# Norm of a later batch in one piece, bias by transposes, and new places for parts of each group

**Profile.** How to read it: one execution, slowest core, us unless ns; L and a number is a source line. 1 busy time by engine, 2 the same in 40 slices (tenths; PEclk the granted TensorE clock), 3 DMA queues, 4 the chain that set the end, 5 groups by cost and what they waited for, 6 DMA issues and landing times.

```text
span 4088.5 us, 45450 instructions
## 1 busy us (share of the span) xinstructions
PE 3345.1 (82%) x13712; PEld 2012.9 (49%) x13712; DVE 3628.7 (89%) x4313; ACT 2462.3 (60%) x3680; POOL 3592.1 (88%) x1756
## 2 busy tenths in 40 slices
PE   6878888878878888788888888888787887887777
PEld 2444454454554545545445454545455455454444
DVE  5989989988989889899899899989998898999896
ACT  4666656656656566566565665666665665655653
POOL 5989899898898888888898988989989889889996
PEclk8888888888989889898888888889898898988888
DMA  5445454554555555545545455555555555555453
GB/s 190 157 160 162 164 170 155 173 168 155 178 163 160 168 161 170 166 156 171 166 162 173 159 162 171 167 164 158 171 165 162 164 166 174 155 169 162 153 167 113
DMA packets 362790, 669.53 MB, mean 164 GB/s; under 512 B 40721, under 2 KB 41105, under 8 KB 361266
## 3 DMA queue, kind: packets, MB, share of 16 engines
q1 hardware_dynamic: 362546, 666.63, 50.4%
HBM read 648.64 MB, written 17.83 MB: 163 GB/s over the span
## 4 chain that ended last, share of the span: by engine, by line
PE 38%; DVE 20%; POOL 19%; issue 15%; DMA 4%; ACT 2%; SPq 0%; DVEq 0%; POOLq 0%; ACTq 0%
PE yt L331 10%; DVE src L732 10%; POOL dbu L652 10%; PE pf L366 8%; PE px L473 7%; PE pb L425 6%; POOL hp L659 5%; POOL ug L683 4%; DVE chd L741 4%; DVE ug L771 2%; DMA b_rep<-bc_dram 2%; DVE hp L732 2%; PE pf L389 2%; PE yt L402 2%; DMA c_rep<-bc_dram 1%
## 5 line engine op out<-in xcount | busy, mean ns | idle before, releaser
L652 POOL TENSOR_TENSOR dbu<-ug,b_rep 128x1024 f32<-128x1024 f32 x1024 | 2407.8, 2363 | 360.3 <-DVE hp L732 215.3
L509 ACT ACTIVATE src<-delta,a_sb 128x512 f32<-128x512 f32 x2048 | 1374.3, 688 | 1232.1 <-DVE chd L741 1092.2
L732 DVE TENSOR_TENSOR_SCAN src<-src,dbu 128x512 f32<-128x512 f32 x1408 | 1648.5, 1213 | 277.1 <-POOL dbu L652 188.9
L331 PEld LDWEIGHTS yt<-ident,chd 128*128 128x128 f32 x5632 | 788.3, 164 | 622.1 <-issue 386.6
L331 PE MATMUL yt<-ident,chd 128*128 128x128 f32 x5632 | 943.9, 315 | 172.9 <-DVE chd L741 172.9
L741 DVE TENSOR_TENSOR chd<-src,c_rep 128x512 f32<-128x512 f32 x1408 | 907.2, 674 | 0.0
L659 POOL TENSOR_TENSOR hp<-hp,c_rep 128x1024 f32<-128x1024 f32 x320 | 755.8, 2362 | 0.0
L732 DVE TENSOR_TENSOR_SCAN hp<-src,dbu 128x512 f32<-128x512 f32 x640 | 745.0, 1204 | 1.7 <-ACT src L509 1.4
L366 PE MATMUL pf<-xnt,w_xt 128*128 128x512 f32 x984 | 542.7, 670 | 46.4 <-issue 28.5
L331 PE MATMUL yt<-ident,hp 128*128 128x128 f32 x2560 | 408.8, 312 | 209.3 <-POOL hp L659 209.0
L331 PEld LDWEIGHTS yt<-ident,hp 128*128 128x128 f32 x2560 | 344.4, 161 | 391.9 <-POOL hp L659 272.0
(11 more groups left out here) (82 smaller groups left out, 2390.2 us busy)
## 6 DMA issues: line engine op xcount, KB each, us to landing
b_rep<-bc_dram SPq DMA_DIRECT2D x1024, 256.0 KB, 3.8
c_rep<-bc_dram SPq DMA_DIRECT2D x1024, 256.0 KB, 3.9
w_xt<-in_w_in SPq DMA_DIRECT2D x128, 256.0 KB, 3.9
w_zt<-in_w_in SPq DMA_DIRECT2D x128, 256.0 KB, 4.8
side<-in_x SPq DMA_DIRECT2D x96, 256.0 KB, 4.6
out<-side SPq DMA_DIRECT2D x64, 256.0 KB, 3.9
yts<-in_x SPq DMA_DIRECT2D x32, 256.0 KB, 4.0
ug<-in_factors SPq DMA_DIRECT2D x4, 1024.0 KB, 10.1
```

Source lines behind the costliest of these rows:

```text
L331: mm = e.matmul(yt[i][:, j, :], data[:, m % 3, i, j * P:(j + 1) * P], ident[:, :], is_transpose=True, start=False, stop=k % NS == NS - 1 a ...
L509: e.activation(src[q % 3][:, :], delta[:, tile % 4, :], ACT.Exp, bias=0.0, scale=a).then_inc(n_decay, 1)
L652: e.tensor_tensor(dbu[:, k % 3, :, :], ug[:, s:s + PAIR, :], b_rep[k % 3][:, None, :].broadcast_to([P, PAIR, TOK]), ALU.mult).then_inc(n_d ...
L732: e.tensor_tensor_scan(to, src[q % 3][:, :], dbu[:, k % 3, i, :], 0.0, ALU.mult, ALU.add).then_inc(n_scan, 1)
```

**Timings so far.**

| | us |
|---|---|
| time, median of 3 runs | 4082.96 |
| the profiled execution's own time | 4090.27 |
| its span in the profile | 4088.5 |
| TensorE matmul busy | 3345.1 (82%) |
| ScalarE busy | 2462.3 (60%) |
| `px<-wdt_sb` L460 (bias matmul), mean of one record | 0.640, x128 records |
| `yt<-ident,hp` L331 (transpose of 128x128), mean of one record | 0.312 |
| `stats<-side` L748 (statistics of the norm), mean of one | 0.669, x32 |
| `stats<-yts` L748, mean of one | 0.683, x32 |

**Reference program.**

```python
xn = layernorm(x)                                  # (16, 512, 512), eps 1e-5
xz = einsum('bld,ed->bel', xn, W_in);  u, z = split(xz, 2, axis=1)
u = silu(causal_conv4(u, conv_w) + conv_b)
dt_r, B, C = split(einsum('bdl,ed->ble', u, W_x), [32, 48], axis=-1)
delta = softplus(einsum('blr,dr->bdl', dt_r, W_dt) + dt_bias)
A = -exp(A_log)
# for every token t:
#   state = state * exp(delta_t * A) + (delta_t * u_t) * B_t ;  y_t = sum_n state * C_t
y = (y + D * u) * silu(z)
s = (y.T @ H) @ W_out.T                            # H: Hadamard matrix / sqrt(1024)
g = silu(einsum('btd,rde->bte', xn, factors) / sqrt(8) + ffn_bias)
out = x + s * g
```

**Patch.** The times in the tables of `norm_at`, `x_at`, `taps_at`, `z_at`, `ffn_at`, `dt_at`, `out_at` and `y_back_at` are set anew, most of them by a few tenths of a step. The norm has buffers of four for its small results, and one power and one shift for all four tiles of 128 tokens; its input goes to `sp` and `du` rather than `side` and `yts`. The gate's bias enters its sum by four transposes of a broadcast column. The products with C keep their states; TensorE adds VectorE's a quarter of a step later, and the load of `c_rep` is asked for two steps ahead, not four. The sum with the residual moves to the next group, `sz` has five buffers and `gf` seven.

```diff
 def norm_at(b, j):
-    return (-96 if b == 0 else -72 if b == 1 else -89.4) + .65 * j
+    return (-96 if b == 0 else -24 - PERIOD if b == 1 else 38.5 - 2 * PERIOD) + .5 * j
+NORM_LOAD = (-8.5, -8.5, -5.6, -5.9)
+NORM_STAT = (-5, -5.1, -3.9, -4)
+NORM_APPLY = (-1.4, -1.3, .1, .3)
 def x_at(b, i):
     if b == 0:
         return -88 + 8 * i
     if b == 1:
-        return (1.25, 7.75, 10, 17.25, 23.75, 26, 33.25, 39.5)[i] - PERIOD
-    return (-6 + (i + 1) // 2) * NS + (1.25 if i % 2 else 9.25 if i == 0 else 8)
+        return (.65, 8.9, 10.7, 16.65, 24.9, 26.7, 32.65, 40.47)[i] - PERIOD
+    return (-6 + (i + 1) // 2) * NS + (4.7 if i == 1 else .65 if i % 2 else 9.25 if i == 0 else 8.9)
...
-XP = -17
+XP = -14.2
 def dt_at(i):
-    return (i // PAIR - 1) * NS + (6.5, 7.25)[i % PAIR]
+    return (i // PAIR - 1) * NS + (7.7, 8.4)[i % PAIR]
 def out_at(j):
-    return PERIOD + j * NS + 4.25
+    return PERIOD + j * NS + 4.6
 def y_back_at(i):
-    return (i // PAIR + 1) * NS + (1.75, 2.6)[i % PAIR]
+    return (i // PAIR + 1) * NS + (2.2, 3)[i % PAIR]
...
-        x_in = [side[1][:, :], side[0][:, :], yts[:, 0, :, :].rearrange("p a b -> p (a b)"),
-                yts[:, 1, :, :].rearrange("p a b -> p (a b)")]
+        x_in = [sp[0][:, :], sp[1][:, :], du[:, 0, :], du[:, 1, :]]
...
-                        if now == slot(x_at(b, i) + .4 * k):
+                        if now == slot(x_at(b, i) + .25 * k):
...
+                                for c in range(KT):
+                                    e.matmul(px[:, c * P:(c + 1) * P], fb[:, c:c + 1].broadcast_to([P, P]), ident[:, :],
+                                             is_transpose=True, start=c == 0, stop=False, skip_group_check=True)
-                            else:
-                                e.matmul(px[:, :], ones, bias_sb, start=False, stop=True).then_inc(n_ffn.sem, 1)
...
-                if part in (8, 10) and 0 <= step - 1 < STEPS and not pooled(step - 1):
-                    accumulate(step - 1, part // 2 - 4)
+                if part in (12, 14) and 0 <= step - 1 < STEPS and not pooled(step - 1):
+                    accumulate(step - 1, part // 2 - 6)
...
             def norm(b, now):
-                for j in range(TT):
-                    if now == slot(norm_at(b, j) - 1.5):
-                        e.wait_ge(n_stat.sem, n_stat.upto(b, 3 * j + 3))
-                        if b > 0 or j >= 2:
-                            e.wait_ge(n_norm.sem, n_norm.upto(b, max(j - 1, 0)))
-                        e.tensor_tensor(rs[:, j % 2, 0:1], mv[:, j % 2, 1:2], power[:, :], ALU.pow).then_inc(n_rstd.sem, 1)
+                if now == slot(norm_at(b, 0) - 2):
+                    e.wait_ge(n_stat.sem, n_stat.upto(b, 3 * TT))
+                    if b == 0:
+                        e.wait_ge(p_power, 1)
+                    else:
+                        e.wait_ge(n_norm.sem, n_norm.upto(b, 0))
+                    e.tensor_tensor(rs[:, :, 0:1], mv[:, :, 1:2], power[:, :, :], ALU.pow).then_inc(n_rstd.sem, 1)
...
                 for j in range(TT):
-                    if now == slot(out_at(j) + 4.25):
+                    if now == slot(out_at(j) + 14.6):
                         e.wait_ge(n_o.sem, n_o.upto(b, j + 1))
...
-                    if now == slot(y_back_at(i) + 1):
+                    if now == slot(y_back_at(i) + 1.15):
...
                 if part == 4 and 0 <= step + 5 < STEPS:
                     load_b(step + 5)
-                if part == 12 and 0 <= step + 4 < STEPS:
-                    load_c(step + 4)
+                if part == 2 and 0 <= step + 2 < STEPS:
+                    load_c(step + 2)
```

More of the change, by code:

```diff
@@ L28 @@
 UG = 26
-SZ = 6
-GF = 6
+SZ = 5
+GF = 7
 LOADS = 7
@@ L64, in taps_at @@
     if b == 1 and i in (1, 4, 7):
-        return x_at(b, i) + 2.25
-    return (x_at(b, i) // NS) * NS + (5.625 if x_at(b, i) % NS < 4 else 14.5)
+        return x_at(b, i) + 1.5
+    return (x_at(b, i) // NS) * NS + (5.6 if x_at(b, i) % NS < 4 else 6.4 if x_at(b, i) % NS < 6 else 14.6)
 def x_silu_at(b, i):
@@ L79, in z_at @@
     if b == 0 and i < 4:
-        return (-5, -3, 2.75, 3)[i]
-    return (i // PAIR - 1) * NS + 2.875 if i % 2 else (i // PAIR - 2) * NS + 9.625
+        return (-5, -3, 3, 3.5)[i]
+    return (i // PAIR - 1) * NS + 3.2 if i % 2 else (i // PAIR - 2) * NS + 9.9
 def z_silu_at(b, i):
@@ L91, in ffn_at @@
     if b == 0:
-        return (11.25, NS + 3.75, NS + 11.25, 2 * NS + 3.75)[j]
-    return (j - 2) * NS + 11.25
+        return (11.2, NS + 4.4, NS + 11.2, 2 * NS + 4.4)[j]
+    return (j - 2) * NS + 11.2
 def ffn_silu_at(b, j):
@@ L137, in dves, with sz_slot @@
     return k - pools(k)
+def sz_slot(p, i):
+    return 3 + p % 2 if i % 2 else p % 3
 def ffns(q):
@@ L172, in program @@
         wx_sb = sb("wx_sb", [P, DT, NX])
-        wdt_sb = sb("wdt_sb", [RANK + 1, DI])
+        wdt_sb = sb("wdt_sb", [RANK, DI])
         wc_sb = sb("wc_sb", [P, DT, DM])
@@ L179, in program @@
         ch = sb("ch", [P, 3, DT])
-        bias_sb = wdt_sb[RANK:RANK + 1, 0:DM]
-        ones = wdt_sb[RANK:RANK + 1, DM:DM + P]
+        fb = sb("fb", [P, KT])
         ug = sb("ug", [P, UG, TOK])
@@ L204, in program @@
         sp = [sb(f"sp{i}", [P, TOK]) for i in range(2)]
[L205 to L208, removed]
+        stats = sb("stats", [P, TT, 6])
+        mv = sb("mv", [P, TT, 2])
+        rs = sb("rs", [P, TT, 2])
+        power = sb("power", [P, TT, 1])
         had = hp[:, 0, 0, 0:P]
-        x_in = [side[1][:, :], side[0][:, :], yts[:, 0, :, :].rearrange("p a b -> p (a b)"),
-                yts[:, 1, :, :].rearrange("p a b -> p (a b)")]
+        x_in = [sp[0][:, :], sp[1][:, :], du[:, 0, :], du[:, 1, :]]
         src = [ps(f"src{i}", [P, TOK]) for i in range(3)]
@@ L232, in program @@
         n_stat = count("n_stat", 3 * TT)
-        n_rstd = count("n_rstd", TT)
-        n_shift = count("n_shift", TT)
+        n_rstd = count("n_rstd", 1)
+        n_shift = count("n_shift", 1)
         n_norm = count("n_norm", TT)
@@ L280, in program @@
         p_act = sem("p_act")
-        p_dve = sem("p_dve")
+        p_power = sem("p_power")
         p_h = sem("p_h")
@@ L287, in program @@
         f_part.append(chd[:, 0:2, :, :].rearrange("p a b c -> p (a b) c"))
-        fold_b = [b_rep[0], b_rep[1], c_rep[0], c_rep[1], c_rep[2], c_rep[3], sp[0], sp[1]]
+        fold_b = [t[:, :] for t in b_rep[:2] + c_rep] + [t[:, :, :].rearrange("p a b -> p (a b)") for t in w_zt]
         def ring(b, i):
@@ L371, in front @@
                 for i in range(DT):
-                    if now == slot(XP + .2 * i):
+                    if now == slot(XP + .4 * (i // 2)):
                         if i == 0:
@@ L395, in back @@
                     t, p = i // PAIR, i % PAIR
-                    if now == slot(t * NS + (1.25, 1.3)[p]):
+                    if now == slot(t * NS + (1.6, 1.65)[p]):
                         e.wait_ge(n_du.sem, n_du.upto(b, i + 1))
@@ L442, in back @@
                 for j in range(TT):
-                    for k in range(KT + 1):
+                    for k in range(KT):
                         if now == slot(ffn_at(b, j) + .4 * k):
@@ L455, in back @@
                                         e.wait_ge(n_o.sem, q - GROUPS + 1)
-                            if k < KT:
-                                e.matmul(px[:, :], xnt[b % 2][:, k, j * P:(j + 1) * P], f_sb[:, k, :],
-                                         start=k == 0, stop=False)
-                            else:
-                                e.matmul(px[:, :], ones, bias_sb, start=False, stop=True).then_inc(n_ffn.sem, 1)
+                                for c in range(KT):
+                                    e.matmul(px[:, c * P:(c + 1) * P], fb[:, c:c + 1].broadcast_to([P, P]), ident[:, :],
+                                             is_transpose=True, start=c == 0, stop=False, skip_group_check=True)
+                            mm = e.matmul(px[:, :], xnt[b % 2][:, k, j * P:(j + 1) * P], f_sb[:, k, :],
+                                          start=False, stop=k == KT - 1, skip_group_check=True)
+                            if k == KT - 1:
+                                mm.then_inc(n_ffn.sem, 1)
                 for j in range(TT):
                     for i in range(DT):
-                        if now == slot(out_at(j) + .4 * i):
+                        if now == slot(out_at(j) + .38 * i):
                             if i == 0:
@@ L512, in norm @@
                 for j in range(TT):
[L513 to L517, removed]
+                    if now == slot(norm_at(b, 0) + NORM_APPLY[j]):
+                        e.wait_ge(n_shift.sem, n_shift.upto(b, 1))
+                        e.activation(x_in[j], x_in[j], ACT.Identity, bias=rs[:, j, 1:2],
+                                     scale=rs[:, j, 0:1]).then_inc(n_norm.sem, 1)
+                    if now == slot(norm_at(b, j) + .4):
                         e.wait_ge(n_xturn.sem, n_xturn.upto(b, j + 1))
@@ L548, in front @@
```

(75 more changed lines are left out.)

31 lines of the change are left out of this document (11 added, 20 removed).

**Effect.** The kernel now needs 0.7% more time.

The changed kernel takes 4113.57 us (median of four runs, 4113.44 to 4114.08) against 4084.74 us before (four runs, 4078.68 to 4091.88). The ratio is 1.007, with a 95% interval of 1.0053 to 1.0088.

A forecast was written before the change was run, and what follows sets the result against it. The prediction took VectorE and GpSimd together to bound the scan. Its terms, 39 + 20 + 10 - 10 - 10 = 49 us, took 4083 to 4034 us, with a range of 3965 to 4092.

The forecast's parts named there:

- VectorE and GpSimd bound the scan: Whole scan: VectorE busy 3628.7 and GpSimd 3592.1 of 4088.5 us; an edit of the order can win VectorE's 11% idle time.
- New waits of the new order: Anywhere in the new order: waits of its own may open, charged at 10 us.
- The norm of the later batches: Group carrying a later batch's norm: about 4.7 us extra, 14 times; half to two thirds comes back, about 39 us.
- Y's way back: VectorE's 80.6 us wait for TensorE's transposes into px: the product stands 0.6 of a step later, giving a quarter, 20 us.
- The sync queue: Early c_rep loads wait for GpSimd's product with C, b_rep loads behind them; GpSimd idles 17.1 us, so 10 us gained.
- The bias: Gate's bias matmul of about 0.6 us becomes four transposes of about 0.3, 64 times: 35 to 40 us on TensorE, 10 charged.
- The way to the other side: Group boundaries: copies, transposes and products start 0.35 to 0.6 step later; at 0.5 us each and little norm gain, about 4100 us.

**Why the prediction was wrong.**

It forecast 4034 us, in a range of 3965 to 4092, faster; measured are 4113.57 us, slower by 0.7%. The main cause is the place of one small operation: ScalarE's first convolution tap, now 1.3 steps behind the start of its projection on TensorE and no longer 1.9. It stands ahead of exps that VectorE's scans need, and waits there for TensorE. The changed kernel with that distance put back to 1.9, for the tiles projected in the second half of a group, took 3962.5 us: the place costs 151 us, and without it the change makes the kernel 3.1% faster (ratio 0.9691, interval 0.9676 to 0.9705). A second place, VectorE's product of y and the gate, costs 101 us when it alone is put back; how the two add up was not measured.

- *VectorE and GpSimd bound the scan, and gains come from VectorE's idle time.* Right. VectorE's busy time hardly moved (3628.7 to 3616.9 us), and all differences are waits.
- *New waits of the new order: 10 us.* This is the step that failed: one place alone costs 151. They were charged without reading one place of the order. The change sets 1.3 for 1.9 beside a projection that took 3.67 us in the profile of before, about one step, and starts it 0.9 of a step later. VectorE's waits for exp went from 85.0 to 258.1 us. The Trainium skill, "Perfetto Trace Analysis", section "Optimization Strategy", says to look at the gaps of the engine that binds and at which semaphore ends them; here that leads to ScalarE's exp, and the cause was one further step back, a wait of 2.15 us of ScalarE for TensorE.
- *The norm of the later batches costs 4.7 us each time, and 39 us come back.* The gain is not shown. The group with the norm and the one after it took 127.2 us before and 130.6 after, but the tap's stalls lie in the same groups. With the tap put back the group with the norm took 61.7 us against 67.5 before; how much of that is the norm's was not separated. How the norm costs VectorE anything was not asked. The longest wait of VectorE in the old norm's group is again a stall by the tap: it waited 7.24 us for a projection, an exp stood behind it, and a scan waited 4.19 us for that exp (kernel before, batch 8):

```profile
2263.86 0.78 ACT L557 ACTIVATE ug<-pf,ch,cw 128x512 f32<-128x512 f32 x1 [7.24 <-PE pf L366]
...
2265.25 1.23 DVE L732 TENSOR_TENSOR_SCAN src<-src,dbu 128x512 f32<-128x512 f32 x1 [4.19 <-ACT src L509]
```

The norm acts through it: TensorE had waited 2.00, 2.20 and 1.05 us for the norm's copies right ahead of that projection, and came late to it. The forecast also left out that moving the norm has a price at the start. The norm of batch 1 went ahead of batch 0's projection to delta, B and C, and the first scan came 14.7 us later. In the old kernel this alone moved it from 93.8 to 106.8 us (and the time by a ratio of 1.0024); put back in the changed kernel it came at 95.9 us and the time fell by 10 us.

- *Y's way back gives 20 us.* VectorE's wait did fall, from 80.6 to 3.2 us. But the product only changed places with a scan, and TensorE, whose next transposes need the bank, now waited 219.0 us for it, against 21.6 before. With the product of the first tile ahead of the scan of step 3 again the changed kernel took 4013.0 us, 101 us less. The forecast took an engine's wait away and didn't ask whom the later product holds up.
- *The sync queue gives 10 us.* Wrong. With only the loads of `c_rep` asked for later, the old kernel took 4094.3 us against 4088.3 (ratio 1.0016), though GpSimd's 17.1 us of waits for `b_rep` were gone.
- *The bias costs 10 us, 35 to 40 us on TensorE.* Wrong in sign. The records of the new transposes sum to 38.4 us, those of the old bias matmul to 71.7. Two durations were misread. The old matmul has two records of 0.64 us, not one, and held TensorE for 1.05 us. A transpose has a record of 0.27 us, but in a row they start 0.11 us apart, so that four of them took 0.44 us. What the new bias is worth in the kernel's time was not measured alone.
- *The way to the other side: each group's boundary pays 0.5 us, since copies, transposes and products start later, and the time is about 4100 us.* Near in number, but not the mechanism that was measured. VectorE's wait at that boundary fell; the later product cost time at steps 3 and 11, by way of TensorE.
- *Left out altogether:* the largest wait of VectorE before, 188.9 us for GpSimd's product with B. The change moves two products of delta and u behind it. That move alone made the old kernel take 3946.8 us (ratio 0.9643, interval 0.9627 to 0.9659). A reader of the profile should begin with the largest wait of the engine that binds, and ask what the diff does to it.

So the change has parts that gain over 3%, and places that take it back, the tap's above all: the twelve batches 2 to 13 took 2990.1 us before and after. What is left is the later first scan (14.7 us), batch 0 (20.6 us more), batch 1 (2.5) and the end (1.5), less 15.7 us in batches 14 and 15, whose steps have fewer projections: together 23.6, as the spans (23.5) say up to rounding. Of batch 0's loss, 8 us go with the tap and 0.7 us with the norm of batch 1; the other 12 were not traced to one part.

**What to carry to other kernels.**

In a kernel of in-order engines, put an operation that waits for a slow producer behind everything that the binding engine needs next, not ahead of it: the same 2 us of ScalarE's waiting cost VectorE 2.12 us in one place and 0.86 us when the operation stood 0.6 of a step later. When a diff shifts many places, check for each pair of producer and consumer how the distance changes, in steps and against the producer's duration, and look first at the binding engine's largest wait. And a move that costs nothing in the steady state may stand on the critical path of the first batch.

**What the runs showed of the hardware.**

TensorE's granted clock fell soon after a stretch in which it was made to wait, so that a projection that must be quick was slow. Windows of the changed kernel (stretch, its length, busy time of TensorE, its weight loads, VectorE, ScalarE and GpSimd with counts, granted clock, DMA share, GB/s):

```profile
2157.00:2159.80 2.80, 1.09 (x2) 0.27 (x2) 2.80 (x5) 2.80 (x6) 2.80 (x2) 1.00 0.64 157
2159.86:2165.20 5.34, 5.34 (x10) 2.27 (x11) 5.30 (x6) 3.25 (x6) 5.34 (x4) 0.68 0.52 171
```

and of the kernel before:

```profile
2116.00:2120.40 4.40, 4.13 (x21) 2.28 (x19) 4.40 (x6) 4.30 (x9) 3.63 (x2) 1.00 0.93 315
2120.50:2124.10 3.60, 3.59 (x9) 1.64 (x10) 3.60 (x5) 3.60 (x7) 3.36 (x3) 1.00 0.05 20
```

The projections in these windows, after and before:

```profile
2159.86 5.37 PE L375 MATMUL pf<-xnt,w_xt 128*128 128x512 f32 x8 [1.76 <-issue]
...
2120.51 3.67 PE L366 MATMUL pf<-xnt,w_xt 128*128 128x512 f32 x8 [0.38 <-issue]
```

After, TensorE was busy 1.09 of 2.80 us ahead of the projection. Its granted clock was then 0.68 on average, between its levels of 2.4 and 1.2 GHz: 1.00 in the first 1.1 us, then 0.54 and 0.50 in windows of 1.2 and 1.3 us, and 0.70 in the last 1.7. The four matmuls (eight records) took 5.37 us. Before, after 4.13 of 4.40 us busy, they took 3.67 at the full clock. The Trainium skill, "TensorE: Matmul & The Clock Gate", section "HAM oscillation", describes bursts of matmuls that run at half the clock because TensorE waited ahead of them. Its case has waits of 3 to 5 us for DMA. The trace agrees in the halving, but the idle stretches here were of 0.42 and 1.76 us, and the first part of the burst still ran at the full clock.

The longer of these, 1.76 us, ended 0.10 us after the end of ScalarE's last read of delta's result in the PSUM bank that the projection writes next. In that group the projection takes 1.70 us longer than before, which is most of the 2.15 us that the tap waits; so a full clock would leave about 0.45 us of it there, an estimate from these rows. No run separates the clock's part of the 151 us. With the tap put back the second-half projections were as slow (5.7 to 7.1 us on average, by group), and cost little.

The power of the norm over four columns took 1.14 us on GpSimd on average against 0.58 for one column, so one power for four tiles takes half of what four powers took.
